# Other buffers for the first eight sums of w_gate, later fifth sums, later residual stores

### What is the reference?

```python
# layer 1: state space mixer of low rank, residual, layer norm
state = u @ W_b_rank @ W_b_state
state = butterfly(state, A_factors)
x = layernorm(u + state @ W_c_rank @ W_c_model + D_vec * u)
# layer 2: feed-forward with ternary weights, residual, layer norm
def ternary_quant(w):
    scale = mean(abs(w)) + 1e-8
    return clip(round(w / scale), -1, 1) * scale
hidden = silu(x @ ternary_quant(W_up).T) * (x @ ternary_quant(W_gate).T)
out = layernorm(x + hidden @ ternary_quant(W_down).T)
```

### Which lines change?

The first eight sums go through sts0 to sts3 alone (each buffer twice), and the buffers in slot15 and slot14 take sums 8 to 11 as their first ones. The groups of up with a fifth sum are 17, 19, 21, 23, 25, 27, 29 and 30 in place of 4, 8, 11, 14, 17, 20, 23 and 26. The residual stores of tiles 0 to 3 are issued behind the piece loads of groups 8, 10, 12 and 14, and no longer behind those of groups 4 to 7.

```diff
     def sum_buf(j):
-        return j % 8 if j < 104 else (j - 104) % 6 if j < 120 else (j - 120) % 4
+        return j % 4 if j < 8 else (j - 4) % 8 if j < 104 else (j - 104) % 6 if j < 120 else (j - 120) % 4
...
             for g in range(4, 2 * G):
                 for p in (W0, W1, D0, D1):
                     load_piece(q_idx(g, p), half_of(*piece_of(g, p)))
-                if 4 <= g < 8:
-                    store_z(g - 4)
+                if g in (8, 10, 12, 14):
+                    store_z(g // 2 - 4)
...
-                more = (7, 14, 21, 28) if m else (4, 8, 11, 14, 17, 20, 23, 26)
+                more = (7, 14, 21, 28) if m else (17, 19, 21, 23, 25, 27, 29, 30)
                 first = 128 * m + 4 * (g if m else g - 1) + len([x for x in more if x < g])
                 piece_sum(first + k)
                 if k == 3 and g in more:
...
                 if g == 1:
                     e.wait_ge(d_st[7], 16)
-                    load_sum(4)
-                    load_sum(5)
+                    load_sum(8)
+                    load_sum(9)
...
                 if g == 1:
                     e.wait_ge(d_st[6], 16)
-                    load_sum(6)
-                    load_sum(7)
+                    load_sum(10)
+                    load_sum(11)
```

### What did one profiled run look like?

How to read it: one execution, slowest core, us unless ns; L and a number is a source line. 1 busy time by engine, 2 the same in 40 slices (tenths; PEclk the granted TensorE clock), 3 DMA queues, 4 the chain that set the end, 5 groups by cost and what they waited for, 6 DMA issues and landing times.

```text
span 1543.2 us, 20634 instructions; the slowest of 8 cores (1533.6 to 1543.2 us)
## 1 busy us (share of the span) xinstructions
PE 1369.4 (89%) x6369; PEld 634.0 (41%) x6369; DVE 873.6 (57%) x1548; ACT 603.6 (39%) x982; POOL 41.6 (3%) x41
## 2 busy tenths in 40 slices
PE   6433219799999999999999999999999999999997
PEld 3322103344444444444444444444444444444443
DVE  2755546355555555567777777777532533434345
ACT  3655534466666566644444444444101100000105
POOL 1222100000000000000000000000000000000000
PEclk9666659899999999999999999999999999999999
DMA  9999998999999999979999999999655645454645
GB/s 299 337 334 343 341 330 275 318 301 331 331 330 331 328 328 319 315 248 338 330 329 329 333 322 331 324 326 314 231 169 187 206 149 157 147 161 145 210 164 218
DMA packets 108445, 430.46 MB, mean 279 GB/s; under 512 B 11553, under 2 KB 11553, under 8 KB 98097
## 3 DMA queue, kind: packets, MB, share of 16 engines
q1 hardware_dynamic: 71152, 293.11, 57.3%
q10 hardware_dynamic: 37186, 136.04, 27.3%
HBM read 412.33 MB, written 16.78 MB: 278 GB/s over the span
## 4 chain that ended last, share of the span: by engine, by line
PE 72%; DMA 20%; ACT 3%; DVE 2%; issue 1%; SPq 1%; ACTq 0%; DVEq 0%
PE pb L539 27%; PE pb L493 22%; PE pb L487 20%; DMA sts<-w_down 6%; DMA slot<-w_up 5%; DMA slot<-w_gate 3%; DMA slot<-u 3%; DMA sts<-w_gate 2%; ACT ost L734 1%; DMA dv_s<-d_vec 1%; ACT sts L650 1%; PE ps_u L434 1%; ACT slot L580 1%; PE ps_u L376 0%; DVE acc_u L791 0%
## 5 line engine op out<-in xcount | busy, mean ns | idle before, releaser
L493 PE MATMUL pb<-xd,blk 128*128 128x512 f16 x2048 | 474.6, 380 | 0.0
L539 PE MATMUL pb<-blk,hid 128*128 128x512 bf16 x1920 | 414.6, 379 | 0.0
L871 DVE TENSOR_SCALAR blk<-stq,hc 128x1024 int16<-128x1024 f32 x324 | 242.5, 748 | 232.6 <-PE pb L539 220.9
L493 PEld LDWEIGHTS pb<-xd,blk 128*128 128x128 bf16 x2048 | 200.9, 98 | 242.8 <-issue 2.8
L539 PEld LDWEIGHTS pb<-blk,hid 128*128 128x128 bf16 x1920 | 187.8, 98 | 226.6
L650 ACT ACTIVATE sts<-sts 128x1024 f32<-128x1024 f32 x200 | 211.2, 1056 | 167.6 <-DMA sts<-w_down 146.2
L487 PE MATMUL pb<-xs,blk 128*128 128x512 f16 x1024 | 254.5, 382 | 17.6 <-ACT pb L681 17.6
L487 PE MATMUL pb<-x,blk 128*128 128x512 f16 x768 | 189.6, 383 | 1.2 <-DVE blk L874 1.2
L874 DVE TENSOR_SCALAR blk<-blk 128x1024 bf16<-128x1024 int16 x376 | 160.6, 427 | 40.6 <-DVE blk L871 0.9
L724 ACT ACTIVATE z<-z,nmr,rstd 128x512 f32<-128x512 f32 x32 | 23.0, 800 | 350.2 <-DMA z<-z_scr 350.2
L487 PEld LDWEIGHTS pb<-xs,blk 128*128 128x128 bf16 x1024 | 100.1, 98 | 141.5 <-issue 23.3
(11 more groups left out here) (102 smaller groups left out, 667.9 us busy)
## 6 DMA issues: line engine op xcount, KB each, us to landing
sts<-w_down ACTq DMA_DIRECT2D x128, 512.0 KB, 11.1
stq<-w_gate SPq DMA_DIRECT2D x128, 512.0 KB, 10.7
stq<-w_down SPq DMA_DIRECT2D x128, 512.0 KB, 4.3
slot<-w_up SPq DMA_DIRECT2D x63, 1024.0 KB, 22.5
stq<-w_up SPq DMA_DIRECT2D x76, 512.0 KB, 12.3
sts<-w_gate ACTq DMA_DIRECT2D x72, 512.0 KB, 16.6
slot<-w_gate ACTq DMA_DIRECT2D x56, 512.0 KB, 18.8
slot<-w_up SPq DMA_DIRECT2D x36, 512.0 KB, 21.3
```

What stands on the lines that cost most here:

```text
L493: mm = e.matmul(bank[:], w[:, 128 * c:128 * (c + 1)], xd[:, T * c + HALF * h:T * c + HALF * (h + 1)], start=False, stop=(c == 7), skip_gro ...
L539: mm = e.matmul(pb[t][:], hid[:, T * (4 * g + k) + 128 * t:T * (4 * g + k) + 128 * (t + 1)], tern_down(n, k // 2)[:, 512 * (k % 2):512 * ( ...
L871: e.tensor_scalar(out=steps, in0=src[:, lo:hi], scalar1=col(m, 0), scalar2=1.0, op0=ALU.mult, op1=ALU.min).then_inc(v_qa, 1)
```

### What were the times without the change?

| | |
|---|---|
| median of 3 runs | 1551.22 us (1547.04 to 1552.12) |
| the profiled execution | 1544.81 us, span 1543.2 us on the slowest core |
| span of the other cores | 1533.6 to 1540.9 us |
| TensorE (PE) busy | 1369.4 us, 89% |
| VectorE (DVE) busy | 873.6 us, 57% |
| ScalarE (ACT) busy | 603.6 us, 39% |
| HBM | 412.33 MB read and 16.78 MB written, 278 GB/s over the span |

### What did the forecast say?

The prediction took TensorE to bound most of up, leaning on a full DMA (332 GB/s). It summed 12 us off and 5 to 9 us back to net about 5 us: 1546 us, range 1539 to 1553.

### Did it help?

About level: a run takes 0.48% more time than it did.

| | before | after |
|---|---|---|
| median | 1548.28 us (1547.04 to 1552.12, 8 runs) | 1556.67 us (1553.18 to 1598.90, 8 runs) |
| ratio | | 1.0048, 95% interval 1.0032 to 1.0063 |
| TensorE busy, on the slowest core | 1369.4 us | 1370.7 us |
| up, mean of the eight cores | 422.5 us | 432.1 us |
| gate, mean of the eight cores | 415.5 us | 416.4 us |

The account below looks back on a forecast made before the run.

Parts of the forecast that it names:

- The change loads sums 4 to 7 earlier, so most of the 12 us in group 2 goes: Group 2 of up: earlier loads of sums 4 to 7, and stores taken out, save most of the 12 us lost.
- No byte goes away; what is saved is owed later: In up: the group 2 stall let a full DMA catch up; without it the same bytes are owed later.
- 5 to 9 us back in later stalls: Middle and end of up: stalls move there, as the DMA has little to spare, costing 5 to 9 us.
- The rival that gave 1555 us: Groups 25 to 31: late last fifth sum, w_gate's total waits, stalls and lower clock cost over 12 us; slower 0.13.
- The fifth sums repay 6.5 us and come back: In up: four fifth sums taken out of groups 4 to 14 repay 6.5 us, then return in groups 17 to 30.

### Why was the prediction wrong?

The prediction was 1546 us, 5 us less, range 1539 to 1553; measured were 1556.67 us, 0.48% more.

**The main cause** is the new buffers for the first sums, which are a loss where they were counted as the gain. Put on top of the late fifth sums and late stores they took the ratio to the kernel before from 1.0003 to 1.0048 and up from 426.0 to 432.1 us. In all four pairs of kernels that differ only in them the ratio is 0.0015 to 0.0058 higher. In the three pairs for which the spans of all cores and runs are on record, their mean is 2.7 to 5.6 us longer, each taken against the kernel before on the same chip. They cost time in two places:

- *Sum 104.* The new formula shifts the ring of eight buffers by four but not the ring of six behind it, so sum 104 is loaded four sums before it is read (eight before the change). In the kernel after it was asked for at 583.28 us, read at 599.91 us after a wait of 8.03 us, and TensorE idled 6.89 us (4.2 to 8.9 us on seven of the eight cores). With only the later rings shifted too, that stall went and the ratio fell from 1.0048 to 1.0004.
- *Group 2.* Loads of sums 8 to 11 stand ahead of those of 6 and 7 in ScalarE's queue. With only these four moved behind sum 7, TensorE's stall in group 2 fell from 8.3 us to 0.2 us and the ratio from 1.0048 to 0.9983. Most of that stall is older than the new buffers: late fifth sums and late stores with the old ones had 6.8 us of it.

Which place costs more depends on the stores. With early stores the new buffers made the stall of group 2 longer by 3.7 to 4.3 us and put 0.1 to 1.7 us near 600 us; with late stores it was 1.3 to 1.5 us in group 2 and 3.8 to 5.3 us near 600 us (TensorE's idle time, means of the cores in pairs of profiled runs).

**"The change loads sums 4 to 7 earlier, so most of the 12 us in group 2 goes": this step failed.** It went by the buffers, which come free earlier, and not by the queue. Sum 7 was the eleventh piece that ScalarE asked for before the change and is the twelfth after it. The stall was 9.7 us before and 8.3 us after, and what it lost is due to the late stores: these alone brought it to 6.6 us, while with the new buffers alone it grew to 14.0 us. The Trainium skill says, in "DMA: Bandwidth & Descriptors", section "Queues, rings and completion order", that each DMA engine takes the descriptors of one queue in ring order and goes round between the queues it has work for. The traces agree: sum 7, asked for at 262.64 us with seven pieces of that queue still to land ahead of it, was not read before 285.04 us. Once it stood eighth, with three ahead, the stall was gone.

**"No byte goes away; what is saved is owed later": right for the bytes, but the sum took the DMA as full.** All eleven kernels move 136.0 to 136.7 MB in up, so a longer up is a lower mean rate (324.1 GB/s before, 316.3 GB/s after), whatever its cause. Worked out from their busy share, the DMA engines had nothing to do for 3.8 of the 422.5 us of up before: up is close to its limit by bytes. After the change it is 12.1 of 432.1 us, and what tells of the cause is where these 8.4 us lie: 5.3 us at 285 to 330 us and 2.7 us at 600 to 620 us, at and behind the two stalls named above. At 285 to 300 us it was busy for 0.77 of the time (0.999 before, means of the cores) and moved 245 GB/s (326 before). SyncE asked for nothing between 260 and 293 us, as in the kernel before, but the stores that gave the DMA work there were gone: SyncE's queue moved 0.83 MB from 285 to 300 us and 1.54 MB before, means of the cores. And a stall that is taken away is not always owed again: with the four loads moved behind sum 7 the time fell by 10 us, and the DMA was without work for 8.4 us in place of 12.1.

**"5 to 9 us back in later stalls": right in kind, too small.** Stalls came at 445 us (VectorE waits for a piece of w_up, 4.36 us idle), at 603 us (6.89 us) and at the total of w_gate (3.30 us), on the slowest core. The first comes with the late stores: it is 4.54 us with these alone and absent with the late fifth sums alone. The second is that of sum 104, which no step had: the buffers of sums 104 on were read off as "six and then four", and how far ahead each is loaded was not worked out. The rival that gave 1555 us had stalls and a slower clock at groups 25 to 31, close to what was measured, but blamed the last fifth sum and the total of w_gate; that one cost 0.6 to 3.5 us over the cores.

**"The fifth sums repay 6.5 us and come back": little came of either.** Alone they made up 3.2 us shorter in the profiled run (time ratio 0.9981, interval 0.9951 to 1.0010, so a gain in time is not certain). With late stores beside them that gain is gone: the ratio is 1.0003 with them and 0.9987 without them on the old buffers, 1.0048 and 1.0045 on the new ones, differences within the intervals. A reason that fits, but that no run singles out: the late stores were asked for at 333 to 410 us and had landed by 439 us, and with late fifth sums the DMA has less slack behind that to catch up in.

**Open.** With the stores early, mending the order of the loads did not mend the new buffers (ratio 1.0026, up 426.2 us; stalls of 4.6 to 6.6 us moved to 311 us, none was left near 600 us). Why the loss stays there is not shown, and both mends in one kernel were not tried.

### What carries over to other kernels?

Where a stage is near its limit by bytes, count a change by what it does to the DMA's work at each moment. A stall through which the DMA stays busy can be made up for later, and one in which the requests run out cannot: the kernel before, with 9.7 us of stall and a full DMA in group 2, was no slower than one with no stall there (ratio 0.9983, interval 0.9945 to 1.0021). A store can be the request that fills such a time: moved away, the four stores here shortened one stall by 3 us and made another of 3.4 us near 440 us (means of the cores). When buffers are rotated, work out for every piece how far ahead it is asked for, at the seams between rings above all, and where it stands in its queue. Parts that seem harmless alone (ratios 0.9981 and 0.9987) can lose that together and cost with a third, so time the pairs.

### What did the runs show that was not expected?

- The DMA engines were busy for 416.6 to 422.2 us of up in the eleven kernels, while up took 419.4 to 432.1 us: up has both engines near their limit, as TensorE too was busy for over nine tenths of it. The DMA was without work for 2.8 us of up at best and for 12.1 us in the kernel after.
- A piece of 0.52 MB on ScalarE's queue took 22.4 us from its issue to its reading when it was asked for last in group 1 (262.64 to 285.04 us), and about 29 us in the kernel with the early stores and the new buffers (263.61 to 293.01 us).
- The clock after a stall: TensorE ran its next four matmuls in 1.86 or 1.87 us, the 1.2 GHz level, after idling 9.03, 6.89 or 3.26 us, and in 1.02 us, the 2.4 GHz level, after idling 2.90 or 2.72 us. In between it went either way: 1.87 us after 2.50 us of idling on one core, 1.02 us after 3.92 us on another. A long stall costs more than its idle time.
